# An expert kernel whose results are added onto the output rows in DRAM by accumulating scatters

## The chip, the cores and the metric

The kernel runs on one core of a Trainium2 chip. The metric is the device time of one execution in microseconds (us). Engines are called PE (matrix multiplication), DVE (vector), ACT (scalar activation), POOL (GpSimd) and SP (SyncE, which here only issues DMAs). Each runs its own instruction stream in order, and they meet at semaphores.

## What is computed

Token ids (64 sequences of 128) go through an embedding with a low-rank part, a causal attention layer, and a mixture of experts. The last part, which the change touches, is, cut to what matters:

```python
h = h + attention(layernorm(h))              # h is 8192 rows of 256
xf = layernorm(h)
shared_out = (silu(xf @ sg.T) * (xf @ su.T)) @ sd.T
# 16 experts in 4 groups; a token takes 2 groups and 4 experts of those
combine = zeros(S, 16).at[arange(S), topk_idx].add(w)
g = einsum('sc,ech->esh', xf, gate_w); u = einsum('sc,ech->esh', xf, up_w)
routed = einsum('esh,ehc->sc', silu(g) * u * combine.T[:, :, None], down_w)
out = h + shared_out + routed
```

## The kernel before

The kernel has three stages. The attention stage leaves h in on-chip memory, 128 partitions by 64 columns of 256 numbers. The **first expert stage** walks 16 blocks of 512 tokens (`block_of`, L1126 for PE). For each block it computes the shared expert, adds it to h (`finish`, L1372, which counts the semaphore `shared_added` up twice), normalizes the next block (`norm`, L1511), routes, and lets POOL scatter each token's normalized row, with its weights and its row number, into the DRAM tensor `expert_rows`, once for each of its two groups of experts (`scatter`, L961 and L965; first all first groups, then, when these have landed, all second groups). Every group of experts has a region of its own there, once for part 0 (blocks 0 to 11) and once for part 1 (blocks 12 to 15). Since a region is read in tiles of 128 rows, 128 rows of pads (weights zero) are written behind its last entry (`scatter_pad`, L969 and L989). POOL does that for part 0 in its loop step 13, between `root` (L945, which gives ACT the factor for a later norm) and the scatters of block 12; each pad scatter waits until the one before has landed. For part 1 it does one pad scatter in each of the tile steps t = 3 to 6.

The **tile stage** walks 134 tiles of 128 rows (99 for part 0, 35 for part 1). SP loads tile t into one of 8 buffers `xs` (`load`, L896) once the scatter of tile t - 8 has landed. PE transposes it (L1154), multiplies it with the gate and up weights of its group (L1168), ACT and DVE make the product (L1573, L1451), POOL weighs it (`weigh_mid`, L996), PE transposes (L1181) and multiplies by the down weights (L1192), ACT copies the result out of PSUM (`copy_result`, L1583) into one of two buffers, and POOL scatters it (`scatter_result`, L1004) to the DRAM tensor `expert_results`, which has one row for each token and each of its two groups. ACT's copy of tile t waits until the scatter of tile t - 2 has landed, since both use the same buffer. In POOL's order `scatter_result(t - 2)` stands right behind `weigh_mid(t)`. Within a tile step ACT's order is silu, copy of result t - 2, copy of turned tile t + 2 (L1568), copy of turned product t - 1 (L1578).

From tile 106 on, beside the tiles, SP fetches the results of part 0 block by block (`fetch`, L900, 1 MB each), DVE adds both rows of each token to h (`add_back`, L1465, four instructions of 512 columns for each block), and from tile 114 SP stores finished blocks of h (`store`, L904, 512 KB each). After the last tile the same is done for the four blocks of part 1. The order is written out by hand with `BACK_TILE`, `ADD_TILE` and `STORE_TILE`. ACT's wait is this one:

```python
act.wait_ge(result_done, t + 1)
need(act, result_in[t % 2], 16 * (t // 2))
nc.scalar.activation(silu[:, t % 2, D:2 * D], out_ps[t % 2][:, 0:D], ACT.Copy).then_inc(result_out, 1)
```

Of the kernel before, what the change touches and what calls it, by code (L numbers as in the profile page):

```python
# [16 lines left out]
ALU = mybir.AluOpType  # L17
# [6 lines left out]
P = 128  # L24
# [31 lines left out]
TILES = (2 * TOK * A_GROUPS // P + 3, 2 * TOK * (GROUPS - A_GROUPS) // P + 3)  # L56
# [3 lines left out]
REGION = (TOK * A_GROUPS + P, TOK * (GROUPS - A_GROUPS) + P)  # L60
DUMMIES = 6
PADS = DUMMIES + 2 * EG
# [5 lines left out]
BACK_TILE = 106  # L68
BUFS = 3
ADD_TILE = 106  # L70
STORE_TILE = 114
# [681 lines left out]
def expert_block(nc, ctx, h, ffn_hi, ffn_lo, ident, router_d, bias_d, out_d):  # L753
    def sb(name, shape, dt=F32):
        return ctx.enter_context(nc.sbuf_tensor(name, shape, dt))
# [8 lines left out]
    results_d = nc.dram_tensor("expert_results", (2 * TOKENS + PADS * P, D), F32, kind="Internal").ap()  # L764
    results = results_d[0:2 * TOKENS, :].rearrange("(k g p t) d -> p g k (t d)", k=2, p=P, t=GT)
# [15 lines left out]
    result_row = sb("result_row", [P, 2, SEQS], I32)  # L781
# [10 lines left out]
    stage = sb("stage", [P, 4 * 1024])  # L792
    rows = stage[:, 0:BUFS * GT * ROW].rearrange("p (b t r) -> p b t r", b=BUFS, t=GT)
# [31 lines left out]
    pad_slot = sb("pad_slot", [P, 2, EG], I32)  # L825
# [51 lines left out]
    back_in = [sem(f"back_in{k}") for k in range(3)]  # L877
    back_added, stored = sem("back_added"), sem("stored")
# [5 lines left out]

    def back_rows(g):
        b = g % BUFS
        flat = stage[:, 2048 * b:2048 * (b + 1)] if b < 2 else xT[:, 1].rearrange("p a k n -> p (a k n)").bitcast(F32)
        return flat.rearrange("p (k n) -> p k n", k=2)

    @block.sync  # L890
    def _(sp):
        def load(t):
            k = t % XS
            row = sp.value_load(table[0:1, 0, t:t + 1], min_val=0, max_val=SLOTS - P)
            need(sp, result_in[t % 2], 16 * (t // 2 - 3))
            sp.dma_start(xs[:, k, :], rows_d[bass.ds(row, P), :]).then_inc(tile_in[k], 16)  # L896

        def fetch(g):
            need(sp, back_added, 4 * (g - BUFS) + 4)
            sp.dma_start(back_rows(g), results[:, g]).then_inc(back_in[g % BUFS], 16)  # L900

        def store(g):
            sp.wait_ge(back_added, 4 * g + 4)
            sp.dma_start(out_rows[:, GT * g:GT * g + GT, :], h[:, GT * g:GT * g + GT, :]).then_inc(stored, 16)  # L904

        sp.dma_start(router_raw, router_d).then_inc(const_in, 16)
        sp.dma_start(bias[:], bias_d).then_inc(const_in, 16)

        sp.wait_ge(tabled, 1)
        sp.wait_ge(dummies_in, 16 * DUMMIES)  # L910
        sp.wait_ge(pads_in[0], 16 * EG)
        for b in range(BUFS):
            sp.wait_ge(scattered[b], GT * 16 * A_GROUPS // BUFS)
        for t in range(ALL_TILES):
            if t == TILES[0]:
                sp.wait_ge(tabled, 2)
                sp.wait_ge(pads_in[1], 16 * EG)
                for b in range(BUFS):
                    sp.wait_ge(scattered[b], GT * 16 * len(range(b, GROUPS, BUFS)))
            load(t)  # L920
            g = (t - BACK_TILE) // 2
            if (t - BACK_TILE) % 2 == 0 and 0 <= g < A_GROUPS:
                if g == 0:
                    for k in range(2):
                        sp.wait_ge(result_in[k], 16 * ((TILES[0] + 1 - k) // 2))
                fetch(g)
            if (t - STORE_TILE) % 2 == 0 and t >= STORE_TILE:
                store((t - STORE_TILE) // 2)
        for k in range(2):
            sp.wait_ge(result_in[k], 16 * (ALL_TILES // 2))  # L930
        for g in range(A_GROUPS, GROUPS):
            fetch(g)
            if g == A_GROUPS + 2:
                for x in range((ALL_TILES - STORE_TILE + 1) // 2, A_GROUPS):
                    store(x)
        for g in range(A_GROUPS, GROUPS):
            store(g)
        sp.wait_ge(stored, 16 * GROUPS)

    @block.gpsimd  # L940
    def _(pool):
# [7 lines left out]
        def number_rows(g):  # L949
            pool.wait_ge(normed, g + 1)  # L950
            nc.gpsimd.tensor_copy(labels[:, g % BUFS, :, :, 4].bitcast(I32), result_row[:, :, GT * g:GT * g + GT]
                                  ).then_inc(row_numbered, 1)
            pool.wait_ge(row_numbered, g + 1)
# [14 lines left out]
        def number_pad(n):  # L968
            nc.gpsimd.iota(pad[:, ROW_AT:ROW_AT + 1].bitcast(I32), pattern=[[0, 1]], base=2 * TOKENS + n * P,  # L969
                           channel_multiplier=1).then_inc(pad_numbered, 1)  # L970

        def lay_dummy(d):
            need(pool, dummies_in, 16 * d)
            number_pad(d)
            pool.wait_ge(pad_numbered, d + 1)
            nc.gpsimd.dma_start(rows_d[DUMMY_ROW + d * P:DUMMY_ROW + (d + 1) * P, :], pad[:]).then_inc(dummies_in, 16)

        def scatter_pad(a, g):
            n = DUMMIES + EG * a + g
            pool.wait_ge(dummies_in, 16 * DUMMIES)  # L980
            if g:
                pool.wait_ge(pads_in[a], 16 * g)
            elif a:
                pool.wait_ge(pads_in[0], 16 * EG)
            number_pad(n)
            pool.wait_ge(pads_ready, a + 1)
            pool.wait_ge(pad_numbered, n + 1)
            at = bass.IndirectOffsetOnAxis(ap=pad_slot[:, a, g:g + 1], axis=0)
            nc.gpsimd.indirect_dma_start(out=rows_d, out_offset=at, in_=pad[:],  # L989
                                         in_offset=None).then_inc(pads_in[a], 16)  # L990
# [10 lines left out]
        def scatter_result(t):  # L1001
            pool.wait_ge(result_out, t + 1)
            at = bass.IndirectOffsetOnAxis(ap=xs[:, t % XS, ROW_AT:ROW_AT + 1].bitcast(I32), axis=0)
            nc.gpsimd.indirect_dma_start(out=results_d, out_offset=at, in_=silu[:, t % 2, D:2 * D],  # L1004
                                         in_offset=None).then_inc(result_in[t % 2], 16)
# [12 lines left out]
        for a in range(2):  # L1018
            for g in range(EG):
                nc.gpsimd.memset(count[0:1, a, g:g + 1], float(BASE[a][g])).then_inc(consts_set, 1)  # L1020
                nc.gpsimd.memset(region_base[:, a, g:g + 1], float(BASE[a][g])).then_inc(consts_set, 1)
                nc.gpsimd.memset(region_step[:, a, g:g + 1],
                                 float(BASE[a][g + 1] - BASE[a][g])).then_inc(consts_set, 1)
# [6 lines left out]
        nc.gpsimd.iota(result_row[:].rearrange("p k (g t) -> p k g t", t=GT),  # L1030
                       pattern=[[TOKENS, 2], [TOK, GROUPS], [1, GT]], base=0, channel_multiplier=GT).then_inc(consts_set, 1)
# [3 lines left out]
        for g in range(GROUPS + 1):  # L1035
            if g > 0:
                number_rows(g - 1)
            if g < GROUPS - 1:
                root(g + 1)
            if g == A_GROUPS + 1:  # L1040
                for x in range(EG):
                    scatter_pad(0, x)
            if g > 0:
                scatter(g - 1, 0)
                scatter(g - 1, 1)
            if g < DUMMIES:
                lay_dummy(g)
        for t in range(ALL_TILES):
            weigh_mid(t)
            if t >= 2:  # L1050
                scatter_result(t - 2)
            if 3 <= t < 3 + EG:
                scatter_pad(1, t - 3)
# [174 lines left out]
    def _(dve):  # L1228
# [170 lines left out]
        def read_ends(a):  # L1399
            dve.wait_ge(ends_done, a + 1)  # L1400
            nc.vector.tensor_scalar(pad_slot[:, a, :], end_ps[a], own_row[:, 0:1], None, ALU.add
# [56 lines left out]
        def add_back(g, k, half):  # L1458
            n = slice(GT * D // 2 * half, GT * D // 2 * (half + 1))
            at = h[:, GT * g:GT * g + GT, :].rearrange("p t d -> p (t d)")[:, n]  # L1460
            if k:
                dve.wait_ge(back_added, 4 * g + half + 1)
            else:
                dve.wait_ge(back_in[g % BUFS], 16 * (g // BUFS + 1))
            tt(at, back_rows(g)[:, k, n], at, ALU.add).then_inc(back_added, 1)  # L1465

# [16 lines left out]
        for t in range(ALL_TILES):  # L1483
            mid(t)
            adds = t - ADD_TILE
            if 0 <= adds < 2 * A_GROUPS:
                add_back(adds // 2, adds % 2, 0)
# [8 lines left out]
            if 0 <= adds < 2 * A_GROUPS:  # L1496
                add_back(adds // 2, adds % 2, 1)
        low_mid(ALL_TILES - 1)
        for g in range(A_GROUPS, GROUPS):
            for k in range(2):  # L1500
                for half in range(2):
                    add_back(g, k, half)
# [167 lines left out]
```

## Time and profile before

| | us |
|---|---|
| median of 3 runs (1470.85 to 1473.93) | 1471.95 |
| the profiled execution, its own time | 1479.58 |
| its span | 1477.8 |
| PE busy in it | 1352.8 (92%) |
| first and last result scatter issued at | 1068.52 and 1452.60 |

The span runs from the first to the last thing that the profiler saw; times in the rows count from its start. Busy time is the time in which an engine had an instruction under way; register moves, waits and DMA issues by SP are not counted.

### The profile page before, as it was taken

The numbers are of one execution on the slowest core, as the hardware profiler recorded it, in microseconds if no ns is written. First come the engines' busy times: TensorE is split into PE (matmuls) and PEld (weight loads), VectorE is DVE, ScalarE is ACT, GpSimd is POOL, SyncE is SP. The second block draws the span as 40 slices with busy tenths as digits, with TensorE's granted clock in tenths as the row PEclk, the third lists the DMA queues.
The fourth block names the chain that finished last, engine by engine and source line by source line (L and its number), as shares of the span: only waits on it lengthen the run. The fifth ranks groups of instructions, "written<-read, shape, count | busy, mean of one in ns | idle before, by whom it ended". The sixth has DMA issues, their size and how long they took to land.

```text
span 1477.8 us, 37104 instructions
## 1 busy us (share of the span) xinstructions
PE 1352.8 (92%) x10980; PEld 1143.1 (77%) x10980; DVE 1067.0 (72%) x4664; ACT 939.0 (64%) x3292; POOL 598.0 (40%) x806
## 2 busy tenths in 40 slices
PE   3899999999999999996899999999789999998772
PEld 3788888888888888885788888878678888887661
DVE  3699999999999999996577777777444444445653
ACT  1688988888988988986555555555245555554331
POOL 2223333223332223320245544554466666665551
PEclk9799999999999999998899999999899999999996
DMA  1000000000110011000011111112133333336966
GB/s 53 17 22 26 25 25 21 18 24 25 25 26 19 19 25 25 25 18 5 16 56 67 58 51 49 56 67 75 55 102 103 103 102 102 103 102 202 284 220 220
DMA packets 56336, 97.46 MB, mean 66 GB/s; under 512 B 10160, under 2 KB 41040, under 8 KB 56016
## 3 DMA queue, kind: packets, MB, share of 16 engines
q1 hardware_dynamic: 37776, 49.40, 11.6%
q0 software_dynamic: 18368, 45.70, 9.1%
q8 instruction: 97, 1.59, 0.4%
q14 instruction: 95, 0.78, 0.2%
HBM read 49.91 MB, written 45.15 MB: 64 GB/s over the span
## 4 chain that ended last, share of the span: by engine, by line
PE 41%; DMA 5%; DVE 3%; issue 2%; POOL 1%; ACT 1%; DVEq 0%; POOLq 0%; ACTq 0%; SPq 0%
PE gate_ps L1168 10%; PE gate_ps L1108 6%; PE out_ps L1120 6%; PE up_ps L1108 6%; PE out_ps L1192 6%; DMA expert_results<-silu,xs 3%; PE up_ps L1181 2%; PE misc_ps L1074 2%; DMA stage<-expert_results 1%; PE misc_ps L1067 1%; PE aux_ps L1154 1%; PE misc_ps L1154 1%; PE aux_ps L1090 1%; POOL hid L996 1%; POOL expert_rows L965 0%
## 5 line engine op out<-in xcount | busy, mean ns | idle before, releaser
L660 ACT ACTIVATE probs<-probs,neg_max 128x128 f32<-128x128 f32 x1024 | 396.5, 391 | 23.7 <-DVE recip L485 15.2
L477 DVE CUSTOM_DVE_ANT_0 probs<-scores_ps,mask 128x128 f32<-128x128 f32 x1024 | 228.1, 281 | 11.2 <-issue 10.9
L1168 PE MATMUL gate_ps<-ffn_hi,xT 128*128 x536 | 205.9, 425 | 3.3 <-DVE xT L1444 3.3
L660 ACT ACTIVATION_READ_ACCUMULATOR probs<-probs,neg_max 128x1 f32 x1024 | 194.6, 190 | 0.0
L229 POOL TENSOR_TENSOR rstd<-var_eps,minus_half 128x2 f32<-128x2 f32 x32 | 23.4, 731 | 403.8 <-DVE var_eps L534 403.8
L345 PE MATMUL turn_ps<-ident,probs 128*128 128x128 f32 x1024 | 150.8, 281 | 9.2 <-ACT probs L660 6.8
L1004 POOL DMA_INDIRECT expert_results<-silu,xs x134 | 135.2, 1009 | 44.9 <-issue 22.9
L965 POOL DMA_INDIRECT expert_rows<-stage,slot_int x128 | 129.1, 1009 | 38.7 <-issue 29.2
L345 PEld LDWEIGHTS turn_ps<-ident,probs 128*128 128x128 f32 x1024 | 114.7, 142 | 29.6 <-issue 25.4
L996 POOL TENSOR_TENSOR hid<-hid,xs 128x256 f32<-128x256 f32 x134 | 90.2, 674 | 110.5 <-DVE hid L1451 110.3
L334 PE MATMUL scores_ps<-kT,qT 32*128 32x256 f32 x1536 | 125.5, 296 | 5.9 <-issue 5.9
L1573 ACT ACTIVATE silu<-gate_ps 128x256 f32<-128x256 f32 x134 | 51.6, 385 | 120.1 <-PE gate_ps L1168 120.1
L1451 DVE TENSOR_TENSOR hid<-gate_ps,silu 128x256 f32<-128x256 f32 x134 | 56.8, 424 | 95.0 <-ACT silu L1573 95.0
L334 PEld LDWEIGHTS scores_ps<-kT,qT 32*128 32x128 f32 x1536 | 100.3, 186 | 27.2 <-issue 23.5
L1168 PEld LDWEIGHTS gate_ps<-ffn_hi,xT 128*128 128x128 f32 x536 | 103.6, 193 | 22.2 <-issue 4.0
L1583 ACT ACTIVATE silu<-out_ps 128x256 f32<-128x256 f32 x134 | 51.5, 385 | 97.9 <-PE out_ps L1192 66.1
L1192 PE MATMUL out_ps<-ffn_hi,hid_hi 128*128 x268 | 85.6, 320 | 25.3 <-DVE hid_lo L1455 25.0
L1168 PE MATMUL gate_ps<-ffn_lo,xT 128*128 x268 | 108.5, 405 | 0.1
L667 ACT ACTIVATE probs_T<-turn_ps 128x512 f32<-128x512 f32 x128 | 75.7, 592 | 39.3 <-PE turn_ps L345 34.6
L1192 PEld LDWEIGHTS out_ps<-ffn_hi,hid_hi 128*128 128x128 f32 x268 | 51.3, 191 | 58.5 <-issue 57.9
L551 DVE COPY probs_T<-turn_ps 128x512 f32<-128x512 f32 x128 | 87.8, 686 | 10.3 <-PE turn_ps L345 10.2
L1541 ACT ACTIVATE hid_hi<-hid 128x512 fp32r<-128x512 f32 x64 | 40.3, 630 | 71.0 <-DVE hid L1359 71.0
(197 smaller groups left out, 3648.5 us busy)
## 6 DMA issues: line engine op xcount, KB each, us to landing
xs<-expert_rows SPq DMA_DIRECT2D x134, 132.0 KB, 2.2
stage<-expert_results SPq DMA_DIRECT2D x11, 1024.0 KB, 6.4
out<-h SPq DMA_DIRECT2D x16, 512.0 KB, 7.7
xT<-expert_results SPq DMA_DIRECT2D x5, 1024.0 KB, 6.3
piece<-in_ffn_w SPq DMA_DIRECT2D x32, 144.0 KB
expert_results<-silu,xs POOLq DMA_INDIRECT x134
expert_rows<-stage,slot_int POOLq DMA_INDIRECT x128, 2.5
probs<-in_attn_w SPq DMA_DIRECT2D x1, 1024.0 KB, 5.1
```

The lines of the kernel that those rows point to most:

```text
L334: mm = nc.tensor.matmul(scores_ps[g][:, c * 2 * P:(c + 1) * 2 * P].rearrange("p (e k) -> p e k", e=2), qT[r:r + 32, a, c, s * P:(s + 1) * ...
L345: mm = nc.tensor.transpose(turn_ps[g % 2][:, j * P:(j + 1) * P], probs[:, 4 * g + j, :], ident[:])
L477: last = nc.vector.tensor_tensor_reduce(probs[:, 4 * g + j, :], scores_ps[g][:, j * P:(j + 1) * P], mask[:], 1.0, NEVER, ALU.add, ALU.min, ...
L551: nc.vector.tensor_copy(probs_T[:, 4 * g:4 * g + 4, :], turn_ps[1][:].rearrange("p (j q) -> p j q", j=4)).then_inc(turn_odd_out, 1)
L660: last = nc.scalar.activation(probs[:, j, :], probs[:, j, :], ACT.Exp, bias=neg_max[:, j:j + 1], scale=-1.0, accum_out=sums[:, j:j + 1])
L965: nc.gpsimd.indirect_dma_start(out=rows_d, out_offset=at, in_=rows[:, b, t, :], in_offset=None).then_inc(scattered[b] if k else first_in, 16)
L996: nc.gpsimd.tensor_tensor(hid[:, q, D:2 * D].rearrange("p (e n) -> p e n", e=4), hid[:, q, 0:D].rearrange("p (e n) -> p e n", e=4), xs[:, ...
L1004: nc.gpsimd.indirect_dma_start(out=results_d, out_offset=at, in_=silu[:, t % 2, D:2 * D], in_offset=None).then_inc(result_in[t % 2], 16)
L1108: mm = nc.tensor.matmul(ps[:], w[a][:, k, c * P:(c + 1) * P], xT[:, parity, b, k, :], start=(k == 0 and n == 0), stop=(k == KC - 1 and n = ...
L1120: mm = nc.tensor.matmul(out_ps[t // 2][:, (t % 2) * D:(t % 2 + 1) * D], hid_r[a][:, p % 2, t * P:(t + 1) * P], down_w[b][:, CH_ROUTED + p, :],
L1168: mm = nc.tensor.matmul(gate_ps[t % 2][:].rearrange("p (w n) -> p w n", w=2), xT[:, 0, a, k, at:at + P], both_w[b][:, :, k, bass.ds(column ...
L1192: mm = nc.tensor.matmul(out_ps[t % 2][:, 0:D], mid[a][:, t % 2, c * P:(c + 1) * P], whole[b][:, bass.ds(2 * column + (DOWN_AT + c * D), D) ...
```

## The change

h is stored in DRAM to the output rows, block by block, in the first expert stage: SP issues store(g) when `finish(g)` is done, blocks 0 to 14 ahead of everything else that SP does for the tiles, block 15 behind the first eight loads. The tile results are no longer scattered as copies to `expert_results`, but by an indirect DMA with `compute_op=ALU.add` straight onto the output rows, so `fetch`, `add_back`, `expert_results` and the closing phase are gone. The row number kept with each scattered row is the output row. Before its first accumulating scatter POOL waits until all of h is stored; before each it waits for the scatter of tile t - 2, and at the first tile of part 1 also for the one just before. So that tiles t and t - 1 never hold the same token, a whole tile of pads stands between two groups: 3 more tiles in each part, 140 in all (102 and 38), and 7 pad scatters in each part where there were 4. The pad rows add zeros to output rows that belong to the other part's tokens.

```diff
-TILES = (2 * TOK * A_GROUPS // P + 3, 2 * TOK * (GROUPS - A_GROUPS) // P + 3)
+TILES = (2 * TOK * A_GROUPS // P + 3 + GAPS, 2 * TOK * (GROUPS - A_GROUPS) // P + 3 + GAPS)
-REGION = (TOK * A_GROUPS + P, TOK * (GROUPS - A_GROUPS) + P)
+REGION = (TOK * A_GROUPS + 2 * P, TOK * (GROUPS - A_GROUPS) + 2 * P)
+PADS_PER_PART = EG + GAPS
+OTHER_ROW = (TOK * A_GROUPS, 0)
...
         def store(g):
-            sp.wait_ge(back_added, 4 * g + 4)
+            sp.wait_ge(shared_added, 2 * g + 2)
             sp.dma_start(out_rows[:, GT * g:GT * g + GT, :], h[:, GT * g:GT * g + GT, :]).then_inc(stored, 16)
...
+        for g in range(GROUPS - 1):
+            store(g)
         sp.wait_ge(tabled, 1)
...
             load(t)
-            g = (t - BACK_TILE) // 2
-            if (t - BACK_TILE) % 2 == 0 and 0 <= g < A_GROUPS:
...
-                fetch(g)
-            if (t - STORE_TILE) % 2 == 0 and t >= STORE_TILE:
-                store((t - STORE_TILE) // 2)
+            if t == XS - 1:
+                store(GROUPS - 1)
+        sp.wait_ge(stored, 16 * GROUPS)
         for k in range(2):
             sp.wait_ge(result_in[k], 16 * (ALL_TILES // 2))
-        for g in range(A_GROUPS, GROUPS):
-            fetch(g)
...
         def scatter_result(t):
             pool.wait_ge(result_out, t + 1)
+            need(pool, result_in[t % 2], 16 * (t // 2))
+            if t == 0:
+                pool.wait_ge(stored, 16 * GROUPS)
+            if t == TILES[0]:
+                pool.wait_ge(result_in[(t - 1) % 2], 16 * ((t - 1) // 2 + 1))
             at = bass.IndirectOffsetOnAxis(ap=xs[:, t % XS, ROW_AT:ROW_AT + 1].bitcast(I32), axis=0)
-            nc.gpsimd.indirect_dma_start(out=results_d, out_offset=at, in_=silu[:, t % 2, D:2 * D],
-                                         in_offset=None).then_inc(result_in[t % 2], 16)
+            nc.gpsimd.indirect_dma_start(out=out_d, out_offset=at, in_=silu[:, t % 2, D:2 * D], in_offset=None,
+                                         compute_op=ALU.add).then_inc(result_in[t % 2], 16)
...
             if g == A_GROUPS + 1:
-                for x in range(EG):
+                for x in range(PADS_PER_PART):
                     scatter_pad(0, x)
...
-            if 3 <= t < 3 + EG:
+            if 3 <= t < 3 + PADS_PER_PART:
                 scatter_pad(1, t - 3)
...
-            adds = t - ADD_TILE
-            if 0 <= adds < 2 * A_GROUPS:
-                add_back(adds // 2, adds % 2, 0)
...
-        for g in range(A_GROUPS, GROUPS):
-            for k in range(2):
-                for half in range(2):
-                    add_back(g, k, half)
```

## Rows read from the trace of the kernel before

**Rows 1.** The page: busy time, share of the span and instructions of PE.
```profile
PE 1352.8 (92%) x10980; PEld 1143.1 (77%) x10980; DVE 1067.0 (72%) x4664; ACT 939.0 (64%) x3292; POOL 598.0 (40%) x806
```
**Rows 2.** Busy time by stretch: PE, PEld, DVE, ACT, POOL, then clock, DMA share, GB/s.
```profile
1100.00:1140.00 40.00, 40.00 (x245) 33.61 (x244) 17.86 (x46) 20.53 (x63) 24.83 (x31) 1.00 0.34 103
...
1380.00:1420.00 40.00, 29.97 (x158) 24.16 (x156) 22.74 (x50) 13.28 (x40) 19.31 (x20) 0.91 0.84 260
...
1452.00:1478.00 26.00, 0.00 (x0) 0.00 (x0) 9.99 (x16) 0.32 (x1) 0.96 (x1) 0.50 0.81 287
```
**Rows 3.** Line L1004 in three stretches: count, ns min/median/max, first and last start.
```profile
L1004 POOL DMA_INDIRECT expert_results<-silu,xs x75: 1008/1008/1017, 1098.1 to 1292.8; - x75
...
L1004 POOL DMA_INDIRECT expert_results<-silu,xs x32: 958/1008/1012, 1343.2 to 1452.6; - x32
...
L1004 POOL DMA_INDIRECT expert_results<-silu,xs x11: 1007/1008/1073, 1068.5 to 1100.7; - x11
```
**Rows 4.** The chain that ended last, in order of time: start, us, what.
```profile
1300.67 4.89 DMA expert_results<-silu,xs
...
1403.10 7.62 DMA expert_results<-silu,xs
...
1452.60 2.39 DMA expert_results<-silu,xs
1455.05 5.46 DMA stage<-expert_results
```
**Rows 5.** Timeline of two steps with a part 1 pad, POOL.
```profile
1071.39 1.01 POOL L1004 DMA_INDIRECT expert_results<-silu,xs  x1 [0.17 <-issue]
...
1075.17 1.07 POOL L1004 DMA_INDIRECT expert_results<-silu,xs  x1 [0.17 <-issue]
```
**Rows 6.** Timeline of POOL around the part 0 pads, and ACT's norm of block 15.
```profile
984.73 0.12 POOL L969 IOTA pad<- 128x1 int32 x1 [1.59 <-DMA expert_rows<-pad,pad_slot]
...
988.72 0.12 POOL L969 IOTA pad<- 128x1 int32 x1 [1.60 <-DMA expert_rows<-pad,pad_slot]
...
1004.79 1.05 POOL L945 TENSOR_TENSOR rstd<-var_eps,minus_half 128x4 f32<-128x4 f32 x1
1005.92 0.20 POOL L947 TENSOR_TENSOR shift<-minus_mean,rstd 128x4 f32<-128x4 f32 x1
...
1016.99 2.07 ACT L1511 ACTIVATE stage<-h,shift,rstd 128x256 f32<-128x256 f32 x4
...
1030.47 0.21 POOL L961 COPY stage<-labels 128x32 f32<-128x32 f32 x1 [8.10 <-DVE labels L1351]
```
**Rows 7.** DMAs: issue to landing (page), and the scatter queue's share between 1100 and 1290.
```profile
xs<-expert_rows SPq DMA_DIRECT2D x134, 132.0 KB, 2.2
...
out<-h SPq DMA_DIRECT2D x16, 512.0 KB, 7.7
...
q0 software_dynamic: 3489, 9.51, 13.3%
```
**Rows 8.** Timeline of one steady tile step, ACT and POOL: start, us, what, idle before.
```profile
1199.96 0.61 POOL L996 TENSOR_TENSOR hid<-hid,xs 128x256 f32<-128x256 f32 x1 [0.85 <-DVE hid L1451]
...
1200.73 1.01 POOL L1004 DMA_INDIRECT expert_results<-silu,xs  x1 [0.17 <-issue]
...
1202.42 0.39 ACT L1583 ACTIVATE silu<-out_ps 128x256 f32<-128x256 f32 x1 [0.40 <-PE out_ps L1192]
...
1202.56 0.61 POOL L996 TENSOR_TENSOR hid<-hid,xs 128x256 f32<-128x256 f32 x1 [0.82 <-DVE hid L1451]
...
1205.03 0.39 ACT L1583 ACTIVATE silu<-out_ps 128x256 f32<-128x256 f32 x1 [0.40 <-PE out_ps L1192]
```
**Rows 9.** Timelines of ACT and of POOL behind a scatter that landed late.
```profile
1305.63 0.38 ACT L1583 ACTIVATE silu<-out_ps 128x256 f32<-128x256 f32 x1 [0.93 <-DMA expert_results<-silu,xs]
...
1306.30 1.01 POOL L1004 DMA_INDIRECT expert_results<-silu,xs  x1 [0.44 <-ACT silu L1583]
```
**Rows 10.** Groups by line of POOL: the pad scatters.
```profile
L989 POOL DMA_INDIRECT expert_rows<-pad,pad_slot x8 | 8.7, 1090 | 6.3 <-POOL pad L969 5.5 <-PE up_ps L1181 0.8
```

More of the change, by code:

```diff
@@ L55 @@
 A_GROUPS = 12
-TILES = (2 * TOK * A_GROUPS // P + 3, 2 * TOK * (GROUPS - A_GROUPS) // P + 3)
+GAPS = EG - 1
+TILES = (2 * TOK * A_GROUPS // P + 3 + GAPS, 2 * TOK * (GROUPS - A_GROUPS) // P + 3 + GAPS)
 TILE0 = (0, TILES[0])
@@ L59 @@
 ALL_TILES = sum(TILES)
-REGION = (TOK * A_GROUPS + P, TOK * (GROUPS - A_GROUPS) + P)
+REGION = (TOK * A_GROUPS + 2 * P, TOK * (GROUPS - A_GROUPS) + 2 * P)
 DUMMIES = 6
-PADS = DUMMIES + 2 * EG
+PADS_PER_PART = EG + GAPS
+OTHER_ROW = (TOK * A_GROUPS, 0)
 DUMMY_ROW = EG * sum(REGION)
@@ L67 @@
 XS = 8
-BACK_TILE = 106
 BUFS = 3
-ADD_TILE = 106
-STORE_TILE = 114
 STEPS = 20
@@ L763, in expert_block @@
     rows_d = nc.dram_tensor("expert_rows", (SLOTS, ROW), F32, kind="Internal").ap()
-    results_d = nc.dram_tensor("expert_results", (2 * TOKENS + PADS * P, D), F32, kind="Internal").ap()
-    results = results_d[0:2 * TOKENS, :].rearrange("(k g p t) d -> p g k (t d)", k=2, p=P, t=GT)
     out_rows = out_d.rearrange("(t p) d -> p t d", p=P)
@@ L780, in expert_block @@
     own_row = sb("own_row", [P, 1])
-    result_row = sb("result_row", [P, 2, SEQS], I32)
+    result_row = sb("result_row", [P, SEQS], I32)
     counter = sb("counter", [1, TILE_MAX])
@@ L791, in expert_block @@
     shift = sb("shift", [P, GT])
-    stage = sb("stage", [P, 4 * 1024])
-    rows = stage[:, 0:BUFS * GT * ROW].rearrange("p (b t r) -> p b t r", b=BUFS, t=GT)
+    rows = sb("rows", [P, BUFS, GT, ROW])
     labels = sb("labels", [P, BUFS, 2, GT, ROW - D])
@@ L824, in expert_block @@
     pad = sb("pad", [P, ROW])
-    pad_slot = sb("pad_slot", [P, 2, EG], I32)
+    pad_slot = sb("pad_slot", [P, 2, 2, EG], I32)
     entries = sb("entries", [1, EG])
@@ L876, in expert_block @@
     result_in = [sem(f"result_in{k}") for k in range(2)]
-    back_in = [sem(f"back_in{k}") for k in range(3)]
-    back_added, stored = sem("back_added"), sem("stored")
+    stored = sem("stored")
     block = ctx.enter_context(nc.Block())
@@ L883, in part @@
         return int(g >= A_GROUPS)
[L885 to L888, printed above, removed]
     @block.sync
@@ L896, in load @@
             sp.dma_start(xs[:, k, :], rows_d[bass.ds(row, P), :]).then_inc(tile_in[k], 16)
-        def fetch(g):
-            need(sp, back_added, 4 * (g - BUFS) + 4)
-            sp.dma_start(back_rows(g), results[:, g]).then_inc(back_in[g % BUFS], 16)
         def store(g):
-            sp.wait_ge(back_added, 4 * g + 4)
+            sp.wait_ge(shared_added, 2 * g + 2)
             sp.dma_start(out_rows[:, GT * g:GT * g + GT, :], h[:, GT * g:GT * g + GT, :]).then_inc(stored, 16)
@@ L907, in _ @@
         sp.dma_start(bias[:], bias_d).then_inc(const_in, 16)
+        for g in range(GROUPS - 1):
+            store(g)
         sp.wait_ge(tabled, 1)
         sp.wait_ge(dummies_in, 16 * DUMMIES)
-        sp.wait_ge(pads_in[0], 16 * EG)
+        sp.wait_ge(pads_in[0], 16 * PADS_PER_PART)
         for b in range(BUFS):
@@ L916, in _ @@
                 sp.wait_ge(tabled, 2)
-                sp.wait_ge(pads_in[1], 16 * EG)
+                sp.wait_ge(pads_in[1], 16 * PADS_PER_PART)
                 for b in range(BUFS):
@@ L920, in _ @@
             load(t)
-            g = (t - BACK_TILE) // 2
-            if (t - BACK_TILE) % 2 == 0 and 0 <= g < A_GROUPS:
-                if g == 0:
-                    for k in range(2):
-                        sp.wait_ge(result_in[k], 16 * ((TILES[0] + 1 - k) // 2))
-                fetch(g)
-            if (t - STORE_TILE) % 2 == 0 and t >= STORE_TILE:
-                store((t - STORE_TILE) // 2)
+            if t == XS - 1:
+                store(GROUPS - 1)
+        sp.wait_ge(stored, 16 * GROUPS)
         for k in range(2):
             sp.wait_ge(result_in[k], 16 * (ALL_TILES // 2))
-        for g in range(A_GROUPS, GROUPS):
-            fetch(g)
-            if g == A_GROUPS + 2:
-                for x in range((ALL_TILES - STORE_TILE + 1) // 2, A_GROUPS):
-                    store(x)
-        for g in range(A_GROUPS, GROUPS):
-            store(g)
-        sp.wait_ge(stored, 16 * GROUPS)
     @block.gpsimd
@@ L950, in number_rows @@
             pool.wait_ge(normed, g + 1)
-            nc.gpsimd.tensor_copy(labels[:, g % BUFS, :, :, 4].bitcast(I32), result_row[:, :, GT * g:GT * g + GT]
+            nc.gpsimd.tensor_copy(labels[:, g % BUFS, :, :, 4].bitcast(I32),
+                                  result_row[:, GT * g:GT * g + GT].unsqueeze(1).to_broadcast([P, 2, GT])
                                   ).then_inc(row_numbered, 1)
@@ L966, in scatter, with number_pad, scatter_pad @@
                                              in_offset=None).then_inc(scattered[b] if k else first_in, 16)
-        def number_pad(n):
-            nc.gpsimd.iota(pad[:, ROW_AT:ROW_AT + 1].bitcast(I32), pattern=[[0, 1]], base=2 * TOKENS + n * P,
+        def number_pad(n, a, x):
+            nc.gpsimd.iota(pad[:, ROW_AT:ROW_AT + 1].bitcast(I32), pattern=[[0, 1]], base=OTHER_ROW[a] + x * P,
                            channel_multiplier=1).then_inc(pad_numbered, 1)
+            pool.wait_ge(pad_numbered, n + 1)
         def lay_dummy(d):
             need(pool, dummies_in, 16 * d)
-            number_pad(d)
-            pool.wait_ge(pad_numbered, d + 1)
+            number_pad(d, d // 3, PADS_PER_PART + d % 3)
             nc.gpsimd.dma_start(rows_d[DUMMY_ROW + d * P:DUMMY_ROW + (d + 1) * P, :], pad[:]).then_inc(dummies_in, 16)
-        def scatter_pad(a, g):
-            n = DUMMIES + EG * a + g
+        def scatter_pad(a, x):
+            n = DUMMIES + PADS_PER_PART * a + x
             pool.wait_ge(dummies_in, 16 * DUMMIES)
-            if g:
-                pool.wait_ge(pads_in[a], 16 * g)
+            if x:
+                pool.wait_ge(pads_in[a], 16 * x)
             elif a:
-                pool.wait_ge(pads_in[0], 16 * EG)
-            number_pad(n)
+                pool.wait_ge(pads_in[0], 16 * PADS_PER_PART)
+            number_pad(n, a, x)
             pool.wait_ge(pads_ready, a + 1)
-            pool.wait_ge(pad_numbered, n + 1)
-            at = bass.IndirectOffsetOnAxis(ap=pad_slot[:, a, g:g + 1], axis=0)
+            at = bass.IndirectOffsetOnAxis(ap=pad_slot[:, a, x // EG, x % EG:x % EG + 1], axis=0)
             nc.gpsimd.indirect_dma_start(out=rows_d, out_offset=at, in_=pad[:],
@@ L1020, in _ @@
                 nc.gpsimd.memset(count[0:1, a, g:g + 1], float(BASE[a][g])).then_inc(consts_set, 1)
-                nc.gpsimd.memset(region_base[:, a, g:g + 1], float(BASE[a][g])).then_inc(consts_set, 1)
+                nc.gpsimd.memset(region_base[:, a, g:g + 1],
+                                 float(BASE[a][g] - (P if g < GAPS else 0))).then_inc(consts_set, 1)
                 nc.gpsimd.memset(region_step[:, a, g:g + 1],
@@ L1029, in _ @@
                        allow_small_or_imprecise_dtypes=True).then_inc(consts_set, 1)
-        nc.gpsimd.iota(result_row[:].rearrange("p k (g t) -> p k g t", t=GT),
-                       pattern=[[TOKENS, 2], [TOK, GROUPS], [1, GT]], base=0, channel_multiplier=GT).then_inc(consts_set, 1)
+        nc.gpsimd.iota(result_row[:], pattern=[[P, SEQS]], base=0, channel_multiplier=1).then_inc(consts_set, 1)
         nc.gpsimd.iota(counter[:], pattern=[[1, TILE_MAX]], base=0, channel_multiplier=0,
@@ L1400, in read_ends @@
             dve.wait_ge(ends_done, a + 1)
-            nc.vector.tensor_scalar(pad_slot[:, a, :], end_ps[a], own_row[:, 0:1], None, ALU.add
+            nc.vector.tensor_scalar(pad_slot[:, a, 1, :], end_ps[a], own_row[:, 0:1], float(P), ALU.add, ALU.add)
+            nc.vector.tensor_scalar(pad_slot[:, a, 0, :], end_ps[a], own_row[:, 0:1], None, ALU.add
                                     ).then_inc(pads_ready, 1)
@@ L1456, in low_mid @@
                ).then_inc(mid_lo, 1)
[L1458 to L1465, printed above, removed]
         for g in range(2):
@@ L1495, in _ @@
                 tile_table(1)
-            if 0 <= adds < 2 * A_GROUPS:
-                add_back(adds // 2, adds % 2, 1)
         low_mid(ALL_TILES - 1)
-        for g in range(A_GROUPS, GROUPS):
-            for k in range(2):
-                for half in range(2):
-                    add_back(g, k, half)
     @block.scalar
```

## The prediction

> **What bounds the kernel now.** I began with the page's busy times [rows 1]: PE is busy 92% of the span, so time is lost only where PE waits. The busy times by stretch say where. In the middle of the tile stage PE is busy 40.00 us of 40 at full clock and the DMA engines a third of the time; between 1380 and 1420 PE has 29.97 us of 40 while DMA stands at 0.84; behind 1452 PE does nothing for the last 26 us [rows 2]. The scatters of line L1004 are a clock for the tiles: between 1098.1 and 1292.8 there are 75 of them, so a tile takes 194.7 / 74 = 2.63 us; the last 32, between 1343.2 and 1452.6, take 109.4 / 31 = 3.53 us [rows 3]. The chain of waits names what is late there: not DVE with its adds, but the result scatter, which takes 7.62 us at 1403.10 where the last one, issued when fetches and stores are through, takes 2.39 [rows 4]. So fetches and stores crowd the DMA engines, the scatter lands late, and ACT's copy and then PE wait.
>
> **What goes.** (1) The closing phase. The last scatter is issued at 1452.60 and the span ends at 1477.8: 25.2 us. Afterwards the end is one landing away. I take 3.5 us for it (below) and 0.4 for the end: 3.9, a gain of 21.3. (2) The crowding. 31 tile intervals took 109.4 us; at 2.63 they take 81.5, and the last few, with no next tile to multiply, are together some 0.5 shorter: 81.0, a gain of 28.4. DVE's 48 half adds beside the tiles go with it and are worth nothing by themselves, since DVE is not what PE waits for there [rows 4].
>
> **What comes.** (3) Six tiles of pads. PE does their whole work: 6 x 2.63 = 15.8 us. Nothing hides them, since PE is full [rows 2]. (4) Three more pad scatters for part 1. A step that holds one is set by POOL: 1075.17 - 1071.39 = 3.78 us instead of 2.63 [rows 5], 3 x 1.15 = 3.5 us. The first ten intervals of the stage took 32.2 us for 26.3 in all [rows 3]; if the table of part 1, which DVE makes there, is given nothing of the 5.9, four pads cost 1.5 each and the term is 4.4. (5) Three more pad scatters for part 0. Each takes 988.72 - 984.73 = 4.0 us or a little less on POOL, so what stands behind them moves by about 11.2: root and shift for block 15 end at 1017.3 instead of 1006.1, and ACT's norm of block 15, which needs them, starts at 1016.99 [rows 6]. The cover is gone to within 0.3 us, and a store of h may lengthen a landing on the way: I take 1 us, with 0 and 5 as ends. After that POOL has an idle stretch of 8.10 before 1030.47 [rows 6] in which it catches up. (6) Stores in the first expert stage: sixteen of 512 KB, which there lie beside an idle DMA system; their 7.7 us [rows 7] were measured in the crowd. SP has nothing else to do, but the eight first loads now queue behind store(14), issued after the finish of block 14, early in block 15; there is a block's time to the first tile. Store(15) follows finish(15) near 1052 and has until 1068.5, when the first scatter goes [rows 3]; even 7.7 us fits. Zero, and if that cover went, at most a few us once. (7) The wait at the first tile of part 1 holds POOL until the scatter before has landed: with 3.5 us, 0.9 later than usual, against 0.82 of POOL's idle time per step [rows 8]. I take 0.5.
>
> **The unknown: the accumulating scatter.** No row of before shows one. It has two prices. First, its **landing**. In the steady step a scatter is issued at 1200.73, and the copy two tiles on starts at 1205.03, after 4.30 us, released by PE and not by the scatter [rows 8]. So a landing under 4.3 costs nothing. POOL's new wait for the scatter of tile t - 2 asks for what ACT's copy has already waited for, so it adds nothing either. When a landing is the releaser, the copy follows at once and the next scatter of the same buffer is issued 1306.30 - 1305.63 = 0.67 later [rows 9]. With every landing at L the step is (L + 0.67) / 2, over 2.63 only for L above 4.59. The nearest rows: a plain scatter, 2.39 [rows 4], is the lower end; a load out of DRAM lands in 2.2 [rows 7], and a load and then a scatter, with nothing overlapped, is 4.6, the upper end as long as the 128 rows are served beside one another. I take the middle, 3.5, for one read of DRAM in front of the write should not also pay the issue and the semaphore a second time. Both ends lie under or at the limit, so the term per tile is 0. The scatters take the DMA queue's engines 13.3% of the time [rows 7]; twice that still leaves them mostly idle. The Trainium skill (DMA: Bandwidth & Descriptors, "Latency and other measured facts") gives HBM access 0.2 us on average and 2 us at high load; as an estimate by that page the landing is 2.6 to 4.4, again without a cost per tile. The same page ("Two DMAs through the same engine are not ordered") tells of read-modify-writes that overlap on one queue, which is why neighbouring tiles must not share a token; no row here shows it. Second, its **issue**. It takes POOL 1.01 us, and POOL idles 0.82 in the steady step [rows 8], so it may grow to 1.83 before POOL sets the pace. POOL's other indirect DMAs, the pads, take 1.09 [rows 10]; I take no change, with twice the 1.01 as upper end.
>
> **The sum.** -21.3 - 28.4 + 15.8 + 3.5 + 1.0 + 0.5 = -28.9 us. The profiled execution would go from 1479.58 to 1450.7. It was 7.6 us slower than the median of the runs shown; I take the same 28.9 off the median: 1471.95 - 28.9 = 1443.0. If all of those 7.6 lie in the crowd and the closing phase that go, the result is 1450.7 instead.
>
> **Rivals.** (A) The forecast: neither price is over its limit.
> (B) Slower: the accumulate lands late. Place: ACT's copy waits on the scatter of two tiles before, and PE behind it, as at 1300.67, where one landing of 4.89 us shows on the chain [rows 4]. Price: 138 steps of (L + 0.67) / 2 - 2.63, or 69 us for each us of L over 4.59. It eats the whole gain at L = 5.0. If the rows of a DMA engine are not overlapped but go in two rounds of read and write, L = 2.39 + 2 x 2.2 = 6.8 and the time is 1443 + 69 x 2.2 = 1595; at L = 5.5 it is 1506. For it: the destination must be read before it is written, twice the reading on the same engines; 7.62 us in a crowd shows how far a landing can go. Against: the crowd will be gone, and 2.39 leaves 2.2 us of room.
> (C) Between: L from 4.6 to 5.0, or many single landings over 4.3. At 4.8: 1443 + 14 = 1457.
> (D) POOL becomes the bound: with an issue of 2.02 its step is 0.61 + 0.17 + 2.02 + 0.03 = 2.83 us, 0.20 x 140 = +28, which is 1471, no change. Against it: 1.01 and 1.09 for indirect DMAs of different shapes [rows 3, 10].
> (E) The change gains less than it says: the late tiles could be held up by more than the crowd. But the chain's late pieces there are all landings, and its steady pieces return as soon as fetches pause, so I give this no chance of its own.
>
> **Chances.** A 0.72, B 0.18, C 0.05, D 0.05. A change under 0.2% (2.9 us) can't be told from none. Faster: A, C and about a third of D, 0.79; no change: part of D and the edge of C and B, 0.02; slower: B and the rest of D, 0.19. The range goes from 1434 (L = 2.4, pads hidden, the last tiles a little better than the mean) to 1490, which takes in A with its bounds, C, D and the edge of B, and leaves out the larger B. The forecast's own range is 1434 to 1454.
>
> **What would show it.** Right: 140 scatters 2.63 us apart up to the last; ACT's copies released by PE L1192, not by the DMA; PE full between 1340 and the end; span some 3 to 5 us beyond the last scatter; the steps with pads at 3.8 us, seven of them; the norm of block 15 near 1017; first scatter near 1068. Wrong: copies released by the DMA throughout with steps over 2.63 (B, C); an indirect DMA on POOL of over 1.8 us and PE waiting for POOL's product (D); a first scatter that waits for the stores.

## The result, and the profile after

The changed kernel takes 1459.4 us in the median of 5 runs (1455.92 to 1462.58) against 1473.91 for the kernel before (1470.85 to 1478.7): ratio 0.9901, 95% interval 0.9874 to 0.9928, so it is faster by 1.0%, or 14.5 us. The forecast was 28.9 us, about twice as much: 1443.0 us, in a range from 1434 to 1490. The profiled execution has a span of 1457.7 us against 1477.8, 20.1 us less.

The busy times by stretch of the changed kernel (PE, PEld, DVE, ACT, POOL, then clock, DMA share, GB/s) answer to [rows 2]:

```profile
1140.00:1180.00 40.00, 39.84 (x240) 32.42 (x238) 17.71 (x45) 19.76 (x60) 32.44 (x31) 1.00 0.63 99
1180.00:1220.00 40.00, 39.13 (x238) 32.30 (x238) 16.87 (x43) 19.33 (x59) 31.88 (x30) 1.00 0.60 98
...
1380.00:1420.00 40.00, 38.96 (x237) 32.22 (x236) 17.62 (x45) 19.45 (x60) 31.92 (x30) 1.00 0.62 98
```

The hole between 1380 and 1420 is nearly gone (PE 38.96 us of 40 instead of 29.97). But in the middle, where PE had 40.00, it has lost up to 0.87 us, the DMA engines are busy 0.63 of the time instead of 0.34 at nearly the same GB/s, and POOL has 32 us of 40 instead of 25. The scatter's line says why. First its group in the page (busy, mean ns, idle before), then its time from issue to landing in the view of that line, then the DMA queues between 1100 and 1290:

```profile
L984 POOL DMA_INDIRECT out<-silu,xs x140 | 220.6, 1576 | 37.4 <-issue 22.1
```
```profile
DMA to landing us min/median/max: 3.5/3.9/5.5
```
```profile
q0 software_dynamic: 10080, 9.18, 41.9%
q1 hardware_dynamic: 10063, 9.45, 19.4%
...
xs<-expert_rows SPq DMA_DIRECT2D x70, 132.0 KB, 2.6
out<-silu,xs POOLq DMA_INDIRECT x71, 4.0
```

An accumulating scatter is issued in 1.58 us instead of 1.01, lands after 3.9 to 4.0 us in the median and 5.5 at most, and its queue takes the engines 41.9% of the time for nearly the bytes that took 13.3% [rows 7]. Both the issue and the median landing lie inside the bounds of the prediction, and under its limits of 1.83 and 4.3. Still ACT's copy is held by it, as the list of waits shows (us in total, times, longest):

```profile
ACT silu L1546 <- DMA out<-silu,xs: 36.0, 37, 2.0
```

A copy that PE releases has some 0.40 us of idle time before it as well [rows 8], so about 36.0 - 37 x 0.40 = 21 us of this are the landings' doing.

The chain of waits (start, us, what) shows one such case, and ACT's timeline beside it shows the copies:

```profile
1187.24 1.58 POOL out L984
...
1189.86 5.25 DMA out<-silu,xs
...
1195.47 0.39 ACT xT L1531
1195.89 0.31 DVE xT L1425
1196.23 0.43 DVE hid_lo L1436
1196.80 0.98 PE out_ps L1172 x6
```
```profile
1186.32 0.39 ACT L1546 ACTIVATE silu<-out_ps 128x256 f32<-128x256 f32 x1 [0.40 <-PE out_ps L1172]
1188.94 0.38 ACT L1546 ACTIVATE silu<-out_ps 128x256 f32<-128x256 f32 x1 [0.39 <-PE out_ps L1172]
1191.65 0.38 ACT L1546 ACTIVATE silu<-out_ps 128x256 f32<-128x256 f32 x1 [0.50 <-DMA out<-silu,xs]
1195.19 0.39 ACT L1546 ACTIVATE silu<-out_ps 128x256 f32<-128x256 f32 x1 [1.42 <-DMA out<-silu,xs]
```

One scatter lands after 5.25 us. The copy that should have come near 1194.2 starts at 1195.19, everything behind it in ACT's order is late by that much, and PE's down matmuls start at 1196.80. The last row of this kind is that of the scatters over most of the tile stage, here from tile 20 on (count, ns, first and last start):

```profile
L984 POOL DMA_INDIRECT out<-silu,xs x113: 1565/1580/1591, 1130.4 to 1435.4; - x113
```

305.0 us over 112 steps are 2.72 us for a tile, where before had 2.63 [rows 3] and the forecast put 2.63. One of the 112 steps is the first tile of part 1, at 4.73 us; the other 111 are 2.71.

### The profile page after: what moved, and what is told of

Same layout as the page of the kernel before. It is cut to its first block, busy times and chain, and to the rows that moved or that the text cites. A ratio compares the mean times of both kernels' runs of the same rounds, so it can differ in the third digit from the quotient of the medians.

```text
span 1457.7 us, 37596 instructions
## 1 busy us (share of the span) xinstructions
PE 1366.9 (94%) x11076; PEld 1148.5 (79%) x11076; DVE 1035.9 (71%) x4620; ACT 947.4 (65%) x3316; POOL 683.3 (47%) x830
## 3 DMA queue, kind: packets, MB, share of 16 engines
q0 software_dynamic: 32384, 47.29, 17.3%
## 4 chain that ended last, share of the span: by engine, by line
PE 32%; POOL 9%; DMA 4%; issue 4%; DVE 2%; ACT 1%; POOLq 0%; ACTq 0%; DVEq 0%
PE gate_ps L1088 6%; PE up_ps L1088 6%; PE out_ps L1100 6%; POOL out L984 6%; PE gate_ps L1148 5%; DMA out<-silu,xs 4%; PE out_ps L1172 3%; POOL hid L971 2%; PE misc_ps L1054 2%; PE misc_ps L1047 1%; PE up_ps L1161 1%; PE aux_ps L1070 1%; POOL expert_rows L941 0%; PE aux_ps L1134 0%; PE misc_ps L1134 0%
## 5 line engine op out<-in xcount | busy, mean ns | idle before, releaser
L659 ACT ACTIVATE probs<-probs,neg_max 128x128 f32<-128x128 f32 x1024 | 396.5, 391 | 23.7 <-DVE recip L484 15.2
L984 POOL DMA_INDIRECT out<-silu,xs x140 | 220.6, 1576 | 37.4 <-issue 22.1
L1148 PE MATMUL gate_ps<-ffn_hi,xT 128*128 x560 | 212.2, 420 | 3.4 <-DVE xT L1425 3.4
L941 POOL DMA_INDIRECT expert_rows<-rows,slot_int x128 | 125.9, 984 | 39.5 <-issue 30.3
L1148 PE MATMUL gate_ps<-ffn_lo,xT 128*128 x280 | 113.4, 405 | 0.4 <-issue 0.4
L1172 PE MATMUL out_ps<-ffn_hi,hid_hi 128*128 x280 | 88.8, 317 | 10.6 <-DVE hid_lo L1436 9.6
```

Source lines behind the costliest of these rows:

```text
L659: last = nc.scalar.activation(probs[:, j, :], probs[:, j, :], ACT.Exp, bias=neg_max[:, j:j + 1], scale=-1.0, accum_out=sums[:, j:j + 1])
L984: nc.gpsimd.indirect_dma_start(out=out_d, out_offset=at, in_=silu[:, t % 2, D:2 * D], in_offset=None, compute_op=ALU.add).then_inc(result_ ...
L1148: mm = nc.tensor.matmul(gate_ps[t % 2][:].rearrange("p (w n) -> p w n", w=2), xT[:, 0, a, k, at:at + P], both_w[b][:, :, k, bass.ds(column ...
L1172: mm = nc.tensor.matmul(out_ps[t % 2][:, 0:D], mid[a][:, t % 2, c * P:(c + 1) * P], whole[b][:, bass.ds(2 * column + (DOWN_AT + c * D), D) ...
```

## Experiments

Two theories stood after the result. **L**: single late landings hold ACT's copy, and PE behind it. **I**: the longer issue uses up POOL's idle time, so POOL's delays reach PE. Times are medians of the runs of each kernel, ratios are to the kernel before on the same chip. Where a gain is split up, the two traces are taken, and an interval is the time between the issues of two neighbouring result scatters.

**Plain scatters.** The add is taken out of the changed kernel; the output lacks the sums.

```diff
-            nc.gpsimd.indirect_dma_start(out=out_d, out_offset=at, in_=silu[:, t % 2, D:2 * D], in_offset=None,
-                                         compute_op=ALU.add).then_inc(result_in[t % 2], 16)
+            nc.gpsimd.indirect_dma_start(out=out_d, out_offset=at, in_=silu[:, t % 2, D:2 * D],
+                                         in_offset=None).then_inc(result_in[t % 2], 16)
```

> The changed kernel with the add taken out of the result scatter: it writes plain rows to the same output rows, so the output lacks the sums; tiles, pads, waits and stores are unchanged. Theory L (single late landings of the accumulating scatter hold ACT's copy, and PE behind it, for some 0.09 us per tile) and theory I (its issue of 1.58 us takes POOL's idle time, so POOL's delays reach PE) both expect landings near 2.4, an issue of 1.0, steps of 2.62 to 2.63 and some 12 us less than the changed kernel: about 1447 us, ratio to before 0.982. If the steps stay at 2.72 both are wrong, and the stores or the pads are the cause.

Measured 1442.04 us, ratio 0.9769 (0.9733 to 0.9805). That is the forecast's own number (1443.0 of 1471.95 is 0.980): without the accumulate the terms add up to what was forecast, though not each of them holds (see below). The accumulate alone costs 17.4 us (1459.4 - 1442.0, the two medians from different chips; by the two ratios it is 19.5, by the two traces 14.3). The DMA queues of this run, between 1100 and 1290, show what else comes with the add:

```profile
q1 hardware_dynamic: 10378, 9.74, 20.8%
q0 software_dynamic: 3456, 9.44, 12.7%
```

3456 packets for 73 scatters are 47 each, and 10080 for 71 are 142 in the changed kernel. Over both whole executions queue 0 has 32384 and 18944 packets, a difference of 13440, or exactly 96 for each of 140 scatters. In the traces the 14.3 us between the spans lie in three places. The first 20 tiles take 62.8 us instead of 57.6: POOL's steps with a pad are 3.86 us instead of 3.3. The next 112 take 305.0 instead of 296.8. The last seven and the end take 1.0 more.

Plain scatters land late at times as well. In the list of waits of this run some copies still wait for one:

```profile
ACT silu L1546 <- DMA out<-silu,xs: 9.6, 11, 1.2
```

The semaphore updates in the traces give the landings one by one, though for the kernel before a few updates are missing, so that single landings may be a little longer. Between 1100 and 1330 its plain scatters land after 2.7 us in the median and 4.9 at most, and 3 of 87 take over 4.3. The accumulating ones land after 4.0 us in the median and 5.3 at most, and 31 of 85 take over 4.3. So the add moves all landings up by some 1.3 us, and that puts a third of them over the limit. What makes single ones late, with or without the add, is not shown.

**Four result buffers.** ACT's copy waits for the scatter of tile t - 4. POOL keeps its wait for t - 2, which guards the output rows.

```diff
-            need(pool, result_in[t % 2], 16 * (t // 2))
+            if t >= 2:
+                pool.wait_ge(result_in[(t - 2) % 4], 16 * ((t - 2) // 4 + 1))
...
-            need(act, result_in[t % 2], 16 * (t // 2))
-            nc.scalar.activation(silu[:, t % 2, D:2 * D], out_ps[t % 2][:, 0:D], ACT.Copy).then_inc(result_out, 1)
+            need(act, result_in[t % 4], 16 * (t // 4))
+            nc.scalar.activation(rows[:, 1, t % 4, 0:D], out_ps[t % 2][:, 0:D], ACT.Copy).then_inc(result_out, 1)
...
+        act.wait_ge(scattered[1], GT * 16 * len(range(1, GROUPS, BUFS)))
```

The four buffers lie in `rows`, the staging tensor of the first expert stage; the last line makes ACT wait once, ahead of the tiles, until that stage's scatters have read it.

> The changed kernel with four result buffers in place of two, so ACT's copy waits for the scatter of tile t - 4; POOL still waits for that of t - 2 before it adds. Theory L expects steps of 2.64, ACT's copies never released by the scatter, and 8 to 11 us less: 1449 to 1451 us, ratio 0.983 to 0.985. Theory I expects no change against the changed kernel: 1459 us, ratio 0.990.

Measured 1445.43 us, ratio 0.9801 (0.9765 to 0.9836). This decides between the theories for the steps without a pad: issue and landing are what they were, and the steps are those of theory L. The page and the timing view of the same line say so:

```profile
L985 POOL DMA_INDIRECT out<-rows,xs x140 | 220.5, 1575 | 40.6 <-issue 31.1
L1547 ACT ACTIVATE rows<-out_ps 128x256 f32<-128x256 f32 x140 | 53.7, 383 | 61.8 <-PE out_ps L1173 61.8
...
out<-rows,xs POOLq DMA_INDIRECT x140, 4.0
```
```profile
L985 POOL DMA_INDIRECT out<-rows,xs x113: 1565/1580/1590, 1125.7 to 1421.1; - x113
```

All of ACT's idle time before the copy is now put down to PE. The step is 295.4 / 112 = 2.64 us with POOL's issue as long as ever. The spans are 14.9 us apart, but 3.0 of these lie before the first result scatter, where this run was already 4 us ahead when its first expert stage began. The tile stage gained 11.9; theory L had put 8 to 11.

In the steps with a pad theory I is right. The first ten intervals take 35.2 us here and 35.9 in the changed kernel, but 31.4 with plain scatters: there POOL sets the step, and the longer issue is paid in full. These 3.8 us are about what is left between this run and the plain one (1445.4 against 1442.0).

**Weighing on DVE.** The product is weighed by DVE right behind its multiplication; POOL has only scatters.

```diff
-            weigh_mid(t)
...
             tt(hid[:, q, 0:D], gate_ps[q][:, D:2 * D], silu[:, q, 0:D], ALU.mult).then_inc(product_done, 1)
+            dve.wait_ge(product_done, t + 1)
+            need(dve, mid_turned, t - 1)
+            tt(hid[:, q, D:2 * D].rearrange("p (e n) -> p e n", e=4),
+               hid[:, q, 0:D].rearrange("p (e n) -> p e n", e=4),
+               xs[:, t % XS, D:D + 4].unsqueeze(2).to_broadcast([P, 4, D // 4]), ALU.mult).then_inc(weighted, 1)
```

> The changed kernel with the weighing of the product on DVE instead of POOL, which leaves POOL only scatters. Theory I expects steps of 2.62 and seven shorter pad steps (about 3.2 us instead of 3.86): 12 + 4 us less, 1443 us, ratio 0.979. Theory L expects the steps to stay at 2.71 and only the pad steps to shrink: 1455 us, ratio 0.987.

Measured 1448.39 us, ratio 0.9816 (0.978 to 0.9852). Neither number fits: the step is 2.68, between the two. Of the 10.6 us between the spans, 3.8 lie before the first result scatter, 2.2 in the first 20 tiles and 4.8 in the next 112; the end takes 0.2 back. For the 4.8 the timeline and the list of waits have a reason, which both theories had left out.

```profile
1201.40 0.39 ACT L1541 ACTIVATE silu<-out_ps 128x256 f32<-128x256 f32 x1 [0.46 <-PE out_ps L1162]
1202.07 1.55 POOL L975 DMA_INDIRECT out<-silu,xs  x1 [0.93 <-ACT silu L1541]
```
```profile
ACT silu L1541 <- DMA out<-silu,xs: 18.6, 15, 3.4
```

The scatter follows the copy after 0.67 us, while in the changed kernel, behind the weighing, it was 0.92 (1188.94 to 1189.86). So a landing has 0.25 us more room before the copy that needs the buffer (4.6 us in the median where PE releases that copy, 4.3 in before), and only 15 copies wait instead of 37. By this the work on POOL mattered, in the steps without a pad, because it issued the scatter later, which is theory L again. No run moves the scatter alone, so this is argued from the count and not shown by itself.

**Both edits.**

> Four result buffers and the weighing on DVE together. Both theories expect steps of 2.62, since ACT no longer waits for landings and POOL has 1 us of room; the pads no longer hold PE at all: 12 + 8 us less than the changed kernel, about 1440 us, ratio 0.977. If it is no better than the better one of the two edits alone, that edit removes the whole cause.

Measured 1436.87 us, ratio 0.9738 (0.9704 to 0.9773). The step is 2.61, and no copy is released by a landing. POOL itself waits 25 times for one, and with nothing else to do it loses nothing that shows. The time is 5.2 us under that of the run with plain scatters, whose step is 2.65; why it is shorter here, no run shows.

**No fetch and no add.** The kernel before, with h stored early and the fetches and adds left out, so that the routed part is missing from the output.

```diff
         def store(g):
-            sp.wait_ge(back_added, 4 * g + 4)
+            sp.wait_ge(shared_added, 2 * g + 2)
...
-                fetch(g)
...
-                add_back(adds // 2, adds % 2, 0)
```

> The kernel before with h stored early, as in the changed kernel, and without the fetches and adds of the expert results: the output lacks the routed part; 134 tiles, 8 pad scatters and plain scatters to expert_results stay. It removes the crowd and the closing phase and adds nothing of the accumulate or of the gap tiles. The prediction's terms (1) and (2) say 21.3 + 1.1 (a plain landing is 2.4 instead of 3.5) + 28.4 = 51 us less than before: about 1424 us, ratio 0.965; steps of 2.63 to the end. Against the run with plain scatters to the output rows (1442 us) the six gap tiles and six more pads then cost 18 us, where the prediction had 20.8. If the part of before that differs from run to run is the crowd, its runs differ by less than those of before.

Measured 1423.7 us, ratio 0.9643 (0.9616 to 0.9671), as expected. So terms (1) and (2) of the prediction have the right size together. The traces give them singly: from the first scatter to the last 353.4 us pass instead of 384.1, which is 30.7 less where (2) put 28.4, and the end comes 3.4 us behind the last scatter instead of 25.2, which is 21.8 less. Between 1343 and the last scatter PE is busy 70.74 us of 74, where before has 29.97 of 40 [rows 2], and the scatters keep their pace to the end:

```profile
1343.00:1417.00 74.00, 70.74 (x429) 58.67 (x427) 31.23 (x79) 35.71 (x108) 44.64 (x55) 1.00 0.31 93
```
```profile
L989 POOL DMA_INDIRECT expert_results<-silu,xs x134: 958/1008/1074, 1063.6 to 1417.0; - x134
```

Against the run with plain scatters, gap tiles, pads and the waits that come with them cost 18.3 us together (1442.04 - 1423.7, medians from different chips). Its six runs lie 5.3 us apart and those of the kernel with both edits 2.2, while the eleven of before beside each lie 10.8 and 15.2 apart. This suggests, from few runs, that a good part of before's spread is in what the change removed.

**Waiting instead of gap tiles.** 134 tiles; every accumulating scatter waits for the one just before.

```diff
-GAPS = EG - 1
+GAPS = 0
...
-            need(pool, result_in[t % 2], 16 * (t // 2))
+            if t >= 1:
+                pool.wait_ge(result_in[(t - 1) % 2], 16 * ((t - 1) // 2 + 1))
...
-            if t == TILES[0]:
-                pool.wait_ge(result_in[(t - 1) % 2], 16 * ((t - 1) // 2 + 1))
```

> The accumulating kernel without gap tiles (134 tiles, 8 pad scatters), where instead every scatter waits until the one just before it has landed. Theory L says that the step is then set by one landing: 3.9 us and 0.1 for the wait, about 4.0, so 133 x 1.3 = 173 us more and 16 + 5 less than the changed kernel: about 1610 us, ratio 1.09. If landings are late only because two scatters are under way at once, they shrink when alone, to about 3 us, and the time is nearer to 1490.

Measured 1692.17 us, ratio 1.1465 (1.1422 to 1.1507). The step is 619.7 / 133 = 4.66 us. The chain of waits, POOL's timeline, and the time from issue to landing over the whole run:

```profile
1302.10 3.78 DMA out<-silu,xs
1306.64 4.32 DMA out<-silu,xs
```
```profile
1302.10 1.57 POOL L983 DMA_INDIRECT out<-silu,xs  x1 [2.39 <-ACT silu L1545]
1303.12 1.21 POOL L971 TENSOR_TENSOR hid<-hid,xs 128x256 f32<-128x256 f32 x1
1306.64 1.57 POOL L983 DMA_INDIRECT out<-silu,xs  x1 [2.31 <-ACT silu L1545]
```
```profile
DMA to landing us min/median/max: 3.5/3.8/5.0
```

The timeline names ACT's copy as what ended POOL's wait, but that copy, released by the same landing, belongs to the next tile; this scatter's own copy had come one step earlier. A landing alone takes 3.8 us in the median, as long as with two under way, so overlap is not what makes it long. Late ones are fewer, though: 10 of 134 take over 4.3 us, against 36 of 140 in the changed kernel; since the tile loads come more slowly here as well, the run does not say which of the two does that. From the landing (1305.88) to the next issue there are 0.76 us, where I had put 0.1, and over 133 steps that is 88 us; the miss is 82. Gap tiles are far the cheaper guard: they and their pads cost 18 us, and the kernel that waits instead is 233 us slower than the one that has them.

**Pads of part 1 at every second tile**, on top of both edits.

```diff
-            if 3 <= t < 3 + PADS_PER_PART:
-                scatter_pad(1, t - 3)
+            if t % 2 and 3 <= t < 3 + 2 * PADS_PER_PART:
+                scatter_pad(1, (t - 3) // 2)
```

> Four result buffers and weighing on DVE, and the seven pad scatters of part 1 at every second tile (3, 5, ... 15) in place of tiles 3 to 9. Theory L: the tile loads of steps 10 to 14 no longer wait for scatters that POOL issued late, 1 to 2 us less than the same kernel without this edit: 1435 us, ratio 0.973. If the stall there comes from DVE's table, no change.

Measured 1435.69 us, ratio 0.9727 (0.9699 to 0.9755). The difference of 1.2 us from the kernel without it is within what the runs differ by, so no gain is shown. PE's time between 1090 and 1100 did go from 8.50 us of 10 to 10.00, and the first 20 intervals take 57.1 us instead of 58.4, as expected, but from the first scatter to the end it is 372.3 us against 372.6. It beats both given kernels.

## Why the prediction was right and where it failed

- *The crowd and the closing phase* (terms 1 and 2): right in mechanism, and near in size. The run without fetch and add saved 52.5 us where the terms, with a plain landing, said 51. The span of the changed kernel ends 4.6 us behind its last scatter; 3.9 was put.
- *Gap tiles, pads and the small terms* (3 to 7): 20.8 forecast, 18.3 measured. Six tiles of 2.63 make 15.8 of it. The pads of part 1 (3.5) were put too high for plain scatters: there, seven pads and ten intervals take 31.4 us, less than before with four (32.2). The norm of block 15 starts at 1016.22, not later than before, for the pad steps were 3.4 us and not 4.0. The wait at the first tile of part 1 was put at 0.5. The interval there is 4.73 us, 2.1 over a usual step, of which the next three steps, at 2.4 each, make good about 0.7. It is made of a landing of 3.85 and of 0.88 from the landing to the next issue, a pause that the term left out. In the run with plain scatters the interval is as long as 4.37, for there just this landing took 3.37 (the chain of waits has it), and the pause 1.00:

```profile
1338.98 1.01 POOL L984 DMA_INDIRECT out<-silu,xs  x1 [0.16 <-issue]
...
1343.35 1.01 POOL L984 DMA_INDIRECT out<-silu,xs  x1 [1.90 <-DMA out<-silu,xs]
```

- *The accumulating scatter*: the step that failed is "Both ends lie under or at the limit, so the term per tile is 0". The landing was taken as one number, 3.5, and held against a limit of 4.3. The median is 3.9 and still under it, but single landings reach 5.5. A landing over the limit holds ACT's copy and PE behind it, and one under it gives nothing back. 37 of 140 copies waited. With the longer pad steps on POOL, the term measured 17.4 us where the sum had 1.1. The rows had a sign of it: the plain scatter that took 4.89 us at 1300.67 [rows 4] came 35 us before SP issues the first fetch (L900, at 1336.2), so it was no work of the crowd and would not go with it; and 2.39 is the landing of the last scatter, with nothing beside it, where the median among the tiles is 2.7. The fetches of before (count, ns, first and last start):

```profile
L900 SPq DMA_DIRECT2D stage<-expert_results x11: 366/433/988, 1336.2 to 1463.1; - x11
```

  The case was in the text as rival C, "many single landings over 4.3", with a time of 1457 and a chance of 0.05, and at 1459.4 the result is that case. That the two times are so near is luck, since 1457 was worked out for a landing of 4.8 throughout.
- *The issue*: no change was taken, 1.01; it is 1.58. Under 1.83 it did not make POOL the bound, as the run with four buffers shows. It does stretch the steps with a pad, by 3.8 us over the first ten intervals, which the sum had at nothing.
- *The landing's price by the Trainium skill*: the estimate by DMA: Bandwidth & Descriptors in the Trainium skill ("Latency and other measured facts") was 2.6 to 4.4; the measured median of 3.9 lies in it, the single landings of up to 5.5 don't.
- *The reference for the sum*: the profiled execution was 7.6 us over the median, and the text took the same 28.9 off both. The traces differ by 20.1, the medians by 14.5. The spread of the runs suggests that the profiled one of before had more of the crowd than the median run; that was argued, not shown by a run of its own.

## What to carry to other kernels

Hold a wait's limit against the spread of what it waits for and not against its middle: with 0.4 us between the median landing and the limit, about a quarter of the copies had to wait for one. A wait that protects a buffer and one that protects the destination can be parted: two more buffers gave back 14 us of the 17 (by the traces of the tile stage 12 of 14) without touching the order of the adds. And the sooner behind the copy a DMA is issued, the more room its landing has, so small work should not stand between the two on the issuing engine. Last, look for late landings in the stretches where nothing is wrong yet: what is late there stays when the crowd goes.

## What the runs showed of the hardware

- An indirect accumulating DMA of 128 rows of 1 KB takes 1.58 us to issue and 3.9 to land in the median (plain: 1.01, and 2.7 in the median of before between 1100 and 1330, 2.39 for its last one [rows 4]), is made of 96 packets more, and takes the DMA engines about three times as long (41.9% against 12.7% of the time for nearly the same bytes).
- From a landing that POOL waits for to the start of its next indirect DMA there are 0.76 us where every scatter waits, and 0.88 and 1.00 at the first tile of part 1 in two other runs.
- The median landing of an accumulating scatter does not get shorter when it is alone on its queue (3.8 us), but fewer are late: 10 of 134 over 4.3 us against 36 of 140.
- Plain scatters land late at times too, with no fetch or store beside them: 4.89 us at 1300.67 in before [rows 4], 3 of 87 over 4.3 between 1100 and 1330.
